# A fused two-layer attention and expert kernel: the close of the third batch's first layer, put behind the layout of the first second-layer batch

## The chip, the cores and the metric

The kernel runs on one core of a Trainium2 chip. The metric is the device time of one launch in microseconds, 506.51 us as the median of three runs (505.43 to 506.56). One more execution was profiled; its own time is 505.28 us, of which the span from the first to the last instruction is 503.5 us.

## The reference, cut to what matters

The input x is 4 batches of 512 tokens of 128 numbers. Two layers are applied, each to a layer norm xn of x.

```python
x = L0_attn_inputs
xn = _layernorm(x, axis=-1)
x = x + _L0_attn_ref(xn, ...) + _L0_ffn_ref(xn, ...)
xn = _layernorm(x, axis=-1)
x = x + _L1_attn_ref(xn, ...) + _L1_ffn_ref(xn, ...)
```

The first layer's attention is linear attention with 16 heads, and it ends with a layer norm of its own:

```python
    x = out + inputs
    mu = x.mean(axis=-1, keepdims=True)
    var = jnp.mean((x - mu) ** 2, axis=-1, keepdims=True)
    return (x - mu) * jax.lax.rsqrt(var + LN_EPS) * gamma + beta
```

Its feed-forward part sends each token to one of 8 experts and adds a shared expert. The second layer is causal softmax attention with 16 query heads and 4 key heads of width 8, with normalised and rotated queries and keys, and a feed-forward part that sends each token to two of 8 experts.

## The kernel before, in words

Everything is on one core, in an order written out by hand for each engine; semaphores join the engines. A batch is four chunks of 128 tokens, and its tile is 128 partitions by 4 chunks by 128.

**First layer.** For each batch b, TensorE forms the products of keys and inputs (line 957), VectorE copies them out (lines 1377 to 1389), TensorE forms the denominators (968), VectorE inverts them and scales the queries (1392 to 1407), and TensorE forms the attention output (1000). VectorE adds the batch's xn to it (1419) and gets the batch's sums in the buffer zt. Then comes the close, finish0 (1349 to 1363): moments of the sums, a reciprocal root by Newton steps on small tiles, standardising in four instructions (1200), times gamma, x plus beta, x plus the result. The 23 expert blocks of the first layer stand between the third and the fourth batch: VectorE forms the third batch's sums, works through the blocks (block_vectors), and closes the third batch right behind them. The fourth batch's sums get their moments at the end of the loop (1428); their roots are taken together with those of the second batch's layer norm, and the fourth batch is closed later, by finish0(B - 1).

**Passing to the second layer.** VectorE's order behind the loop is: the copies of the first batch's query/key/value pieces, a shared-expert addition, the layout of the first batch (pack_norm, pack_rotate, pack_split, pack_lay; "packing" for short), two more shared-expert additions, the layer norm of the second batch, the close of the fourth batch, the layer norm of the third and fourth batch, and then the 16 groups of the second layer's attention. The code counts batches from zero: the fourth batch is number 3, and the second query/key/value product of the second batch is the piece ("qkv", 1, 1).

**What orders the work around it.** Behind each score tile (group, t) TensorE fills at most one further piece, by the table BEHIND (308): the transposed xn of the second batch behind (0, 1), its two query/key/value products behind (0, 2) and (0, 3), the transposed xn of the third and fourth batch behind (1, 2) and (1, 3). All pieces behind the first nine use one bank of the accumulator. A piece is filled only when the one ahead of it has been copied out (1010), and VectorE takes a query/key/value piece at its own place in the same order. GpSimd splits the second layer's expert weights (split_experts, 607) and afterwards scatters the tokens once VectorE has their slots (669). SP and ScalarE issue the other transfers.

**Buffers.** zt holds the sums of whichever batch is at hand. yb holds the outputs of four expert blocks on the way to memory; the first layer's blocks are stored before the fourth batch's sums are formed, and the second layer's blocks write to it much later.

Of the kernel before, what the change touches and what calls it, by code (L numbers as in the profile page):

```python
# [15 lines left out]
B, N = 4, 512  # L16
CPB = N // P
# [34 lines left out]
def den_row(pair, half, part):  # L52

    return 32 * (pair % 4) + 4 * part + 2 * (pair // 4) + half
# [31 lines left out]
def build(nc, x_d, wq_d, wk_d, wvT_d, wfc_d, gamma_d, beta_d, gate_d, shg_d, shu_d, shd_d,  # L86
# [3 lines left out]
    def sb(name, shape, dt=F32):  # L90
        return ctx.enter_context(nc.sbuf_tensor(name, shape, dt))
# [4 lines left out]
    with ctx:  # L96
# [77 lines left out]
        zt = sb("zt", [P, CPB, D])  # L174
# [8 lines left out]
        yb = sb("yb", [P, DEPTH, D])  # L183
# [29 lines left out]
        def bank(i):  # L213
            return ps[:, i, :]
# [286 lines left out]
        def shared_add(v, b):  # L501
            v.wait_ge(shy_ps, b + 1)
            xb4 = x[:, b * CPB:(b + 1) * CPB, :]
            nc.vector.tensor_tensor(xb4, xb4, bank(5 - b % 2).rearrange("p (c d) -> p c d", c=CPB),
                                    ALU.add).then_inc(shy_out, 1)
# [656 lines left out]
        def _(v):  # L1162
            count = [0]

            def tick(ins):
                count[0] += 1
                ins.then_inc(chain, 1)

            def sync():
                v.wait_ge(chain, count[0])  # L1170

            def link(ins):
                tick(ins)
                sync()

            V = nc.vector
# [11 lines left out]
            def moments(src, n, at=0):  # L1188

                for i in range(n):  # L1190
                    tick(V.bn_stats(st[:, at + i, :], src(i)))
                sync()
                for i in range(n):
                    tick(V.bn_aggr(mv[:, at + i, :], st[:, at + i, :]))
                sync()

            def standardise(src, dst, n, at=0, done=None, times=1):

                for i in range(n):
                    last = V.tensor_scalar(dst(i), src(i), mv[:, at + i, 0:1], ny[:, at + i:at + i + 1],  # L1200
                                           ALU.subtract, ALU.mult)
                    if done is not None and i == n - 1:
                        last.then_inc(done, times)
                    else:
                        tick(last)
                sync()
# [5 lines left out]
            def normalise(src, dst, n, done=None, times=1, more=0):  # L1212


                moments(src, n)
                deviations(n + more)
                standardise(src, dst, n, 0, done, times)
# [31 lines left out]
            def take_ranks():  # L1249

                tick(V.tensor_copy(tot[:].rearrange("p c e -> p (c e)"), bank(7)[:, C * E:2 * C * E]))
                return V.tensor_copy(pos[:].rearrange("p c e -> p (c e)"), bank(7)[:, 0:C * E])
# [82 lines left out]
            def layer_norm1(b, m, more=0):  # L1335

                v.wait_ge(shy_out, b + m)
                for q in range(b, b + m):
                    v.wait_ge(gathered[0][q], 16 * CPB)
                xm = x[:, b * CPB:(b + m) * CPB, :]  # L1340
                link(V.tensor_tensor(xm, xm, xs[:, b * CPB:(b + m) * CPB, :], ALU.add))
                normalise(lambda i: x[:, b * CPB + i, :], lambda i: xn[:, b * CPB + i, 0:D], m * CPB, xn_done[1], m,
                          more)


            def chunk_of_zt(i):
                return zt[:, i, :]

            def finish0(b):

                v.wait_ge(y_out, b + 1)
                if b < B - 1:
                    normalise(chunk_of_zt, chunk_of_zt, CPB)
                else:
                    standardise(chunk_of_zt, chunk_of_zt, CPB, CPB)
                if b == 0:
                    v.wait_ge(affine_in, 32)
                g4 = gamma[:].rearrange("p (o d) -> p o d", o=1).broadcast_to([P, CPB, D])
                b4 = beta[:].rearrange("p (o d) -> p o d", o=1).broadcast_to([P, CPB, D])
                xb4 = x[:, b * CPB:(b + 1) * CPB, :]  # L1360
                link(V.tensor_tensor(zt[:], zt[:], g4, ALU.mult))
                link(V.tensor_tensor(xb4, xb4, b4, ALU.add))
                link(V.tensor_tensor(xb4, xb4, zt[:], ALU.add))

            v.wait_ge(pool_set, 2)
            for b in range(B):
                if b == 1:
                    v.wait_ge(ranks, 1)
                    take_ranks().then_inc(ranks_out, 1)
                    v.wait_ge(ranks_out, 1)  # L1370
                v.wait_ge(xk_ps, b + 1)
                if b >= 1:
                    v.wait_ge(den_ps, b)
                    v.wait_ge(xkT_ps, b)
                for k in range(3):
                    u0, m = 3 * k, min(3, PAIRS - 3 * k)
                    src = bank(4 + k)[:, 0:m * (D + 1)].rearrange("p (u n) -> p u n", u=m)
                    for par in range(2):
                        rows = slice(DK * par, DK * par + DK)
                        for first4 in (True, False):  # L1380
                            us = [u for u in range(u0, u0 + m) if (u < 4) == first4]
                            if us:
                                c0 = den_row(us[0], par, 0) % 32
                                sums = src[rows, us[0] - u0:us[-1] - u0 + 1, D:D + 1].broadcast_to([DK, len(us), 3])
                                tick(V.tensor_copy(ksB[rows, us[0]:us[-1] + 1, c0:c0 + 9:4], sums))
                    last = V.tensor_copy(xk[:, u0:u0 + m, :], src[:, :, 0:D])
                    if k < 2:
                        tick(last)
                last.then_inc(xk_out, 1)
                sync()  # L1390
                v.wait_ge(den_ps, b + 1)
                link(V.tensor_scalar(dsb, bank(7), DEN_EPS, None, ALU.add))
                link(V.reciprocal(rr, dsb))

                part = const[:, K_PART:K_PART + 2]
                link(V.tensor_copy(mid[:], rr))
                link(V.scalar_tensor_tensor(out=dsb, in0=mid[:], scalar=part[:, 0:1], in1=rr,
                                            op0=ALU.mult, op1=ALU.add))
                link(V.tensor_copy(mid[:], dsb))
                link(V.scalar_tensor_tensor(out=rr, in0=mid[:], scalar=part[:, 1:2], in1=dsb,  # L1400
                                            op0=ALU.mult, op1=ALU.add))
                if b >= 1:
                    v.wait_ge(bc_ps, 8 * b)
                V.tensor_copy(rd3[:], rr).then_inc(rd3_set, 1)
                for u in range(PAIRS):
                    v.wait_ge(bc_ps, 8 * b + u + 1)
                    V.tensor_tensor(QT[:, b % 2, u, :], QT[:, b % 2, u, :], bank(6 + u % 2), ALU.mult).then_inc(qs_set, 1)  # L1407
                if b == 0:
                    v.wait_ge(lg_out, 1)
                    choose(0)  # L1410
                if b == 1:
                    place(0)
                    V.tensor_tensor(xs[:], xn[:, :, 0:D], score[:].rearrange("p (c o) -> p c o", o=1).broadcast_to([P, C, D]),  # L1413
                                    ALU.mult).then_inc(xs_set, 1)
                if b == B - 1:
                    shared_add(v, 0)
                    layer_norm1(0, 1)
                v.wait_ge(y_ps, b + 1)
                V.tensor_tensor(zt[:], bank(4).rearrange("p (c d) -> p c d", c=CPB),
                                xn[:, b * CPB:(b + 1) * CPB, 0:D], ALU.add).then_inc(y_out, 1)  # L1420
                if b + 1 == BLOCKS0_AHEAD:
                    block_vectors(v, 0)
                if b < B - 1:
                    finish0(b)
                else:

                    v.wait_ge(y_out, B)
                    moments(chunk_of_zt, CPB, CPB)

            def take_qkv(b, i):  # L1430

# [126 lines left out]
            shared_add(v, 3)  # L1558
            layer_norm1(1, 1, CPB)
            finish0(B - 1)  # L1560
            layer_norm1(2, 2)
            for gi in range(GROUPS):
                b, g = divmod(gi, G1)
# [53 lines left out]
```

## Time and profile before

| what | before |
|---|---|
| median of three runs | 506.51 us |
| the profiled execution's own time | 505.28 us |
| its span | 503.5 us |
| mean granted TensorE clock | 0.939 of 2.4 GHz |
| TensorE, VectorE, ScalarE, GpSimd busy | 83%, 64%, 47%, 28% of the span |

The page gives busy time by engine and the chain of work that ended last, followed back from the end: each piece of it is what released the next. The timeline lists instructions by start time, with the idle time ahead of each in brackets and what ended it. PE is TensorE, DVE VectorE, ACT ScalarE, POOL GpSimd. In the span the third batch's close runs from 199.63 to 206.72 us, the packing of the first batch ends near 272, and the fourth batch's close ends near 282.

### The profile page before, as it was taken

How to read it: one execution, taken by the hardware profiler on the slowest of the kernel's cores; microseconds unless marked ns; L12 is line 12 of the kernel's file. 1: busy time of each engine (PE TensorE's matmuls, PEld its weight loads, DVE VectorE, ACT ScalarE, POOL GpSimd, SP SyncE). 2: the span in 40 equal slices, each digit the busy share in tenths (PEclk: the TensorE clock that was granted, in tenths of full speed). 3: DMA queues.
4: the chain of work that ended last, by engine and by line, in shares of the span. 5: the costliest groups of instructions: out<-in, count | busy, mean ns of one | idle time of the engine just before them, and what ended most of it. 6: DMA issues, size and time to landing. Idle time of an engine off the chain costs nothing.

```text
span 503.5 us, 9694 instructions
## 1 busy us (share of the span) xinstructions
PE 416.5 (83%) x3289; PEld 293.7 (58%) x3289; DVE 322.4 (64%) x946; ACT 238.2 (47%) x385; POOL 141.2 (28%) x135
## 2 busy tenths in 40 slices
PE   0897999999997998986603689886969999899995
PEld 0777769669674765866502345443548887555443
DVE  5941484789722665789799988685788777400072
ACT  2361340430524553251003655864766666589883
POOL 1200000005713000688285000277700000077700
PEclk9997999999998999999955778998999999999999
DMA  8990000000100221001700000011112323122212
GB/s 258 363 370 1 1 0 1 2 0 28 54 27 21 75 78 48 22 21 30 265 0 1 0 2 1 12 53 53 50 47 75 86 82 87 40 54 55 53 38 59
DMA packets 37672, 31.65 MB, mean 63 GB/s; under 512 B 4224, under 2 KB 35328, under 8 KB 37376
## 3 DMA queue, kind: packets, MB, share of 16 engines
q1 hardware_dynamic: 31616, 22.20, 13.9%
q0 software_dynamic: 3072, 6.30, 4.4%
q10 hardware_dynamic: 2944, 2.59, 1.7%
q8 instruction: 28, 0.46, 0.4%
q14 instruction: 12, 0.10, 0.1%
HBM read 18.75 MB, written 12.32 MB: 62 GB/s over the span
## 4 chain that ended last, share of the span: by engine, by line
PE 60%; DVE 28%; ACT 5%; issue 3%; DMA 2%; ACTq 0%; DVEq 0%
PE ps L824 7%; PE ps L1077 6%; PE ps L474 6%; PE ps L457 6%; PE ps L451 4%; PE ps L1059 4%; PE ps L957 3%; PE ps L1062 3%; PE ps L1000 3%; PE ps L466 3%; DMA arenaA<-in_wfc 2%; DVE arenaB L1484 2%; DVE arenaA L1407 2%; PE ps L968 2%; PE ps L444 2%
## 5 line engine op out<-in xcount | busy, mean ns | idle before, releaser
L801 ACT ACTIVATE arenaA<-ps 128x1024 f32<-128x1024 f32 x80 | 80.1, 1034 | 35.4 <-PE ps L1062 35.1
L629 POOL DMA_INDIRECT xs<-sorted_y,slot x32 | 31.2, 975 | 126.5 <-DMA sorted_y<-yb 117.8
L715 ACT ACTIVATE arenaA<-ps 128x1024 f32<-128x1024 f32 x32 | 32.8, 1025 | 70.0 <-PE ps L824 70.0
L1077 PE MATMUL ps<-arenaA,arenaC 128*32 128x256 f32 (+2 forms) x640 | 50.1, 410 | 0.0
L623 POOL DMA_INDIRECT sorted_x<-xn,slot x32 | 32.0, 1000 | 61.7 <-DVE slot L1297 52.2
L522 DVE TENSOR_TENSOR act<-sg,ps 128x256 f32<-128x256 f32 x62 | 26.1, 421 | 34.0 <-ACT sg L394 33.1
L474 PEld LDWEIGHTS ps<-experts,aT 128*128 128x128 f32 x248 | 34.7, 190 | 20.1 <-issue 18.9
L623 POOL DMA_INDIRECT sorted_x<-xs,slot x16 | 15.7, 984 | 105.4 <-DVE xs L1413 100.8
L474 PE MATMUL ps<-experts,aT 128*128 x248 | 39.1, 280 | 2.5 <-ACT aT L398 2.5
L824 PE MATMUL ps<-high,low 128*128 128x512 f32 x144 | 39.2, 411 | 0.0
L1059 PE MATMUL ps<-arenaA 64*128 64x512 bf16 (+3 forms) x256 | 33.7, 323 | 5.3 <-ACT arenaA L706 2.5
L394 ACT ACTIVATE sg<-ps 128x256 f32<-128x256 f32 x62 | 23.8, 384 | 23.7 <-PE ps L451 11.8
L702 ACT ACTIVATE arenaA<-ps 128x1024 bf16<-128x1024 bf16 x16 | 16.2, 1026 | 37.5 <-PE ps L1039 37.2
L398 ACT ACTIVATE aT<-ps 128x256 f32<-128x256 f32 x62 | 23.8, 384 | 21.3 <-PE ps L466 21.3
L957 PE MATMUL ps<-xn,arenaA 128*128 128x129 f32 x256 | 32.2, 291 | 1.7 <-DVE lg L1333 1.0
L1039 PE MATMUL ps<-identb,arenaB 128*128 128x128 bf16 x128 | 11.7, 249 | 25.6 <-DVE arenaB L1484 24.7
L957 PEld LDWEIGHTS ps<-xn,arenaA 128*128 128x128 f32 x256 | 31.7, 206 | 1.9 <-issue 1.9
L1062 PE MATMUL ps<-maskb,identb 128*128 128x128 bf16 x256 | 29.9, 233 | 0.0
L824 PEld LDWEIGHTS ps<-high,low 128*128 128x128 f32 x144 | 26.6, 189 | 5.6 <-issue 0.2
L1000 PEld LDWEIGHTS ps<-arenaB,arenaA 128*128 128x128 f32 x256 | 29.1, 192 | 0.3
L1000 PE MATMUL ps<-arenaB,arenaA 128*128 128x128 f32 x256 | 29.2, 275 | 0.0
L524 DVE TENSOR_TENSOR act<-act,ps 128x256 f32<-128x256 f32 x62 | 26.1, 421 | 2.1
(198 smaller groups left out, 848.4 us busy)
## 6 DMA issues: line engine op xcount, KB each, us to landing
experts<-in_experts SPq DMA_DIRECT2D x2, 3072.0 KB, 14.5
xb<-sorted_x SPq DMA_DIRECT2D x62, 64.0 KB, 1.8
sorted_y<-yb SPq DMA_DIRECT2D x62, 64.0 KB, 1.6
sorted_x<-zero SPq DMA_DIRECT2D x1, 2496.0 KB, 23.8
sorted_x<-zero SPq DMA_DIRECT2D x1, 1472.0 KB, 16.7
x<-in_x SPq DMA_DIRECT2D x4, 256.0 KB, 6.2
out_x<-x SPq DMA_DIRECT2D x4, 256.0 KB, 2.3
const<-in_const ACTq DMA_DIRECT2D x1, 640.0 KB, 10.6
```

The costliest lines, as they stand in the source:

```text
L457: out = nc.tensor.matmul(bank(2 + t % 2), x_part[:, t % 2, :].bitcast(F32R), w[:].bitcast(F32R)[:, bass.ds(at[t], GU)], start=first, stop= ...
L474: last = nc.tensor.matmul(bank(6 + t % 2)[:, 0:D], aT[:, t % 2, a * P:(a + 1) * P], experts[:, bass.ds(at[t] + (down0 + a * D), D)], start ...
L623: pool.indirect_dma_start(out=xs_dr[l][:, :], out_offset=bass.IndirectOffsetOnAxis(slot[l + k][:, c:c + 1], 0), in_=src(c), in_offset=None ...
L629: pool.indirect_dma_start(out=dst(c), out_offset=None, in_=y_dr[l][:, :], in_offset=bass.IndirectOffsetOnAxis(slot[l + k][:, c:c + 1], 0)) ...
L715: nc.scalar.activation(dst, pair_banks(n), fn).then_inc(unit_out, 1)
L801: nc.scalar.activation(pT[:, n % 4, :].rearrange("p (a n) -> p a n", a=2), pair_banks(n), ACT.Exp, scale=float(1.0 / np.sqrt(np.float32(HD ...
L824: out = nc.tensor.matmul(dst, lhs.bitcast(F32R), rhs.bitcast(F32R), start=first, stop=last)
L957: last = nc.tensor.matmul(dst, Ks[:, i, u * P:(u + 1) * P], xn[:, b * CPB + i, :], start=(i == 0), stop=(i == CPB - 1))
L1000: last = nc.tensor.matmul(bank(4)[:, i * D:(i + 1) * D], QT[:, b % 2, u, i * P:(i + 1) * P], kvw[:, u, :], start=(u == 0), stop=(u == PAIR ...
L1059: nc.tensor.matmul(banks[:, bk, col:col + w], kT[rows, b % 2, g, kc * P:(kc + 1) * P], qT[rows, b % 2, h // 2, kc * P:N], start=(col == 0) ...
L1062: last = nc.tensor.matmul(banks[:, bk, col:col + P], identb[:], maskb[:], start=False, stop=(hh, kc, bk, col) in TILES[t][-2:])
L1077: last = nc.tensor.matmul(bank(4 + gi % 2)[VW * hh:VW * hh + VW, q0:q1], v9[:, b * CPB + kc, g, :], pT[:, (gi * NT + t) % 4, c0:c0 + q1 - q0],
```

## The change

The fourth batch's sums go to yb in place of zt, so that zt keeps the third batch's sums. The third batch is no longer closed behind the first layer's expert blocks; it is closed behind the fourth batch, ahead of the layer norm of the third and fourth batch. No instruction is added or dropped, and the shapes are as before.

```diff
+            def sums_of(b):
+                return yb if b == B - 1 else zt
 
             def finish0(b):
+
+                zt = sums_of(b)
+
+                def chunk_of_zt(i):
+                    return zt[:, i, :]
...
                 v.wait_ge(y_ps, b + 1)
-                V.tensor_tensor(zt[:], bank(4).rearrange("p (c d) -> p c d", c=CPB),
+                V.tensor_tensor(sums_of(b)[:], bank(4).rearrange("p (c d) -> p c d", c=CPB),
                                 xn[:, b * CPB:(b + 1) * CPB, 0:D], ALU.add).then_inc(y_out, 1)
                 if b + 1 == BLOCKS0_AHEAD:
                     block_vectors(v, 0)
-                if b < B - 1:
+                if b < B - 2:
                     finish0(b)
-                else:
-
+                elif b == B - 1:
                     v.wait_ge(y_out, B)
-                    moments(chunk_of_zt, CPB, CPB)
+                    moments(lambda i: yb[:, i, :], CPB, CPB)
...
             layer_norm1(1, 1, CPB)
             finish0(B - 1)
+            finish0(B - 2)
             layer_norm1(2, 2)
```

## Rows read from the trace of the kernel before

**Rows 1.** The page: busy us, share, count by engine; then the chain's shares.

```profile
PE 416.5 (83%) x3289; PEld 293.7 (58%) x3289; DVE 322.4 (64%) x946; ACT 238.2 (47%) x385; POOL 141.2 (28%) x135
...
PE 60%; DVE 28%; ACT 5%; issue 3%; DMA 2%; ACTq 0%; DVEq 0%
PE ps L824 7%; PE ps L1077 6%; PE ps L474 6%; PE ps L457 6%; PE ps L451 4%; PE ps L1059 4%; PE ps L957 3%; PE ps L1062 3%; PE ps L1000 3%; PE ps L466 3%; DMA arenaA<-in_wfc 2%; DVE arenaB L1484 2%; DVE arenaA L1407 2%; PE ps L968 2%; PE ps L444 2%
```

**Rows 2.** VectorE's timeline: start us, us, instruction, out<-in, [idle us before <-releaser].

```profile
199.42 0.29 DVE L530 COPY yb<-ps 128x128 f32<-128x128 f32 x1 [1.25 <-PE ps L474]
199.63 0.86 DVE L1191 BATCH_NORM_STATS2 st<-zt 128x6 f32<-128x128 f32 x4
...
203.33 1.22 DVE L1200 TENSOR_SCALAR zt<-zt,mv,ny 128x128 f32<-128x128 f32 x4
...
206.03 0.69 DVE L1363 TENSOR_TENSOR x<-x,zt 128x512 f32<-128x512 f32 x1
207.54 0.37 DVE L1385 COPY ksB<-ps 64x9 f32<-64x9 f32 x2 [0.82 <-PE ps L957]
```

**Rows 3.** TensorE's timeline, the fourth batch's products.

```profile
200.07 7.38 PE L957 MATMUL ps<-xn,arenaA 128*128 128x129 f32 x64 [0.69 <-DVE yb L530]
```

**Rows 4.** The chain in order of time, 255 to 375: start us, us, what.

```profile
281.50 0.70 DVE x L1363
282.23 1.23 DVE x L1341
```

**Rows 5.** The timeline of all engines, 262 to 300.

```profile
287.13 0.40 PE L1062 MATMUL ps<-maskb,identb 128*128 128x128 bf16 x4
...
290.78 0.28 DVE L1438 COPY arenaC<-ps 128x32 f32<-128x32 f32 x2
...
291.11 1.65 PE L1029 MATMUL ps<-wqkv,arenaA 128*128 128x192 f32 x4 [3.59 <-DVE arenaC L1438]
...
293.67 1.02 ACT L801 ACTIVATE arenaA<-ps 128x1024 f32<-128x1024 f32 x1 [5.08 <-PE ps L1062]
```

**Rows 6.** VectorE's timeline, the second batch's close.

```profile
117.37 0.87 DVE L1191 BATCH_NORM_STATS2 st<-zt 128x6 f32<-128x128 f32 x4
...
123.75 0.69 DVE L1363 TENSOR_TENSOR x<-x,zt 128x512 f32<-128x512 f32 x1
```

**Rows 7.** VectorE's timeline, the first layer norm of the second layer.

```profile
228.16 0.87 DVE L1191 BATCH_NORM_STATS2 st<-x 128x6 f32<-128x128 f32 x4
...
237.46 0.68 DVE L1419 TENSOR_TENSOR zt<-ps,xn 128x512 f32<-128x512 f32 x1
```

**Rows 8.** GpSimd's timeline over the whole span.

```profile
210.53 1.28 POOL L655 TENSOR_TENSOR arenaA<-arenaC,arenaB 128x512 f32<-128x512 f32 x1 [2.99 <-ACT arenaB L746]
...
268.99 2.10 POOL L619 COPY experts<-experts 128x2048 f32<-128x2048 f32 x1
323.29 1.04 POOL L623 DMA_INDIRECT sorted_x<-xn,slot  x1 [52.20 <-DVE slot L1297]
```

**Rows 9.** Stretches: length, busy us of each engine (instructions), granted clock, DMA.

```profile
287.53:291.11 3.58, 0.00 (x0) 0.00 (x0) 3.39 (x16) 1.02 (x1) 0.00 (x0) 0.74 0.00 0
291.11:295.40 4.29, 4.29 (x24) 1.98 (x24) 2.53 (x7) 1.02 (x1) 0.00 (x0) 0.50 0.00 2
295.40:302.00 6.60, 6.60 (x76) 3.26 (x76) 6.05 (x19) 5.24 (x7) 0.00 (x0) 0.95 0.01 2
```

**Rows 10.** Waits, 291 to 373: who waited for whom, us, times, longest.

```profile
DVE arenaB L1433 <- PE ps L1029: 14.7, 5, 4.4
```

**Rows 11.** The timeline of VectorE: packing of the first, then the second batch.

```profile
252.94 1.69 DVE L1468 TENSOR_TENSOR arenaB<-arenaB 128x640 f32<-128x640 f32 x1
...
265.45 5.91 DVE L1484 COPY arenaB<-arenaB 128x1536 bf16<-128x1536 bf16 x3
...
301.89 0.82 DVE L1468 TENSOR_TENSOR arenaB<-arenaB 128x640 f32<-128x640 f32 x1
...
306.05 1.36 DVE L1484 COPY arenaB<-arenaB 128x1536 bf16<-128x1536 bf16 x3
```

More of the change, by code:

```diff
@@ L1343, in layer_norm1 @@
                           more)
-            def chunk_of_zt(i):
-                return zt[:, i, :]
+            def sums_of(b):
+                return yb if b == B - 1 else zt
             def finish0(b):
+                zt = sums_of(b)
+                def chunk_of_zt(i):
+                    return zt[:, i, :]
                 v.wait_ge(y_out, b + 1)
```

## The prediction, made before the changed kernel was run

> **What bounds the kernel now.** I read the page first: its busy table and its chain shares [rows 1]. TensorE is busy for 83% of the span, VectorE for 64%, and the chain that ended last is 60% TensorE and 28% VectorE. GpSimd does not appear in it, and its DMA share of 2% is the first load of the program. So the span is a baton passed between TensorE and VectorE, and work on VectorE costs time exactly where VectorE holds the baton. The change moves one block of VectorE work, the close of the third batch's first layer ("the close" below: moments, reciprocal root, standardise, times gamma, plus beta, into x). I therefore ask of two places who holds the baton: where the close is now, and where it will be.
>
> The old place is read in VectorE's timeline [rows 2]. The last copy of the expert blocks starts at 199.42, the close runs from 199.63 to 206.03 + 0.69 = 206.72, and the next VectorE instruction, the first copy of the fourth batch's products, starts at 207.54 after 0.82 us of idling for TensorE's line 957. TensorE's timeline shows why: the 64 passes of these products run from 200.07 for 7.38 us, to 207.45 [rows 3]. Here TensorE holds the baton, and the close lies wholly beside it.
>
> The new place is read in the chain in order of time [rows 4, 5]. It runs through VectorE without a gap: the fourth batch's close ends at 281.50 + 0.70, the layer norm of the third and fourth batch starts at 282.23 with its addition, and at 291.11 TensorE takes over with the second query/key/value product of the second batch. The timeline of all engines shows what the others do in that stretch [rows 5]: TensorE's last work ends at 287.13 + 0.40 = 287.53, it idles 3.59 us, and it is released by VectorE's copy that ends at 290.78 + 0.28 = 291.06. ScalarE idles 5.08 us for the same reason, one step further on. So VectorE alone sets the time at which TensorE and ScalarE resume.
>
> **The change part by part.**
>
> *Removed from the old place.* The close takes 206.72 - 199.63 = 7.09 us there. It was hidden by TensorE's 7.38 us, which start 0.36 us after VectorE's last copy ends (199.71 against 200.07) and need nothing of the close. Taking the close away leaves VectorE idle from 199.71 to about 207.54 in place of 0.82 us. Saving: 0. Bounds: at most the bit by which the products run faster with VectorE quiet; the trace has no quiet sample, so I bound it by the copy's own start after the products' end, 207.54 - 207.45 = 0.1 us. A loss has no cause here, since no instruction is added. I take 0.
>
> *Added at the new place.* The same instructions are queued between 282.19 and 282.23. Their cost is the same 7.09 us plus one gap of 0.04, 7.13 us. The second batch's close, also beside a busy TensorE, took from 117.37 to 123.75 + 0.69 = 124.44, 7.07 us [rows 6]. I take 7.1 us. The wait at its head is for a sum that was ready long before (the third sum is formed ahead of the blocks), so it costs 0. Queued behind it are the layer norm of the third and fourth batch, the copies of the second batch's first query/key/value piece, and the second batch's whole packing. TensorE waits for the copies, with all its score tiles behind that in order; ScalarE's exponentials wait for the score tiles. Nothing covers the 7.1 us: TensorE was idle already. TensorE's wait should become 3.59 + 7.1 = 10.7 us, ScalarE's 5.08 + 7.1 = 12.2 us.
>
> The upper bound for this term is the close run beside GpSimd's elementwise work. The like work for the first batch (moments to standardise, without the three last instructions) ran beside it from 228.16 to 237.46, 9.30 us [rows 7]; in the old place the same part took 203.33 + 1.22 - 199.63 = 4.92 us [rows 2]. So that neighbour adds 4.4 us. But GpSimd ends its split of the experts at 268.99 + 2.10 = 271.09 and starts its next work at 323.29 [rows 8], so at 282 to 290 it is silent and I add nothing. The lower bound is the 7.07 above.
>
> *The other buffer.* The fourth batch's sums go to yb, which has the shape of zt, and the same four moments and four standardise instructions read it; the buffer's stores were finished before these sums exist. Cost 0, since the instruction count and shapes are unchanged.
>
> *Downstream.* From 291.11 TensorE, ScalarE and VectorE all start 7.1 us later. For the shift to shrink, something must bind later that doesn't move along. GpSimd's scatter at 323.29 waits for slots that VectorE computes, so it moves too [rows 8]. The page's chain has no transfer but the first load [rows 1]. I take the whole shift.
>
> *TensorE's clock.* It stood at 0.74 on average over the 3.59 us of idling and at 0.50 (1.2 GHz) for the first 4.29 us of work after it [rows 9]. A longer idle meets the same low level at its end, so I take 0. Bounds: the restarted stretch run at 2.4 GHz would save half of 4.29, 2.1 us; as much again at 1.2 GHz would add 2.1 us.
>
> Sum: -0 + 7.1 + 0 = +7.1 us, 1.4%. On the profiled execution's own 505.28 us that gives 512.4; on the median of the three runs, 506.51, it gives 513.6. Two of the four executions known are near 505.4 and two near 506.5, so I take 513.3, nearer the median.
>
> **The rivals.**
>
> *Taken up behind (not slower).* VectorE idles 14.7 us in five waits for TensorE's line 1029 between 291 and 373 [rows 10]. If TensorE were not held at 287.53 by VectorE's copies, these idles would swallow all 7.1 us and the time would stay at 506.5. It decides from the point where the copies of the second batch's first piece gate TensorE's next fill. Against it: TensorE restarts 0.05 us after those copies end [rows 5]. 5%.
>
> *A better meeting with GpSimd.* The first batch's packing runs beside GpSimd's split of the experts and is slow there: from 252.94 to 265.45 + 5.91 = 271.36, 18.42 us, against 301.89 to 306.05 + 1.36 = 307.41, 5.52 us, for the second batch [rows 11], a factor of 3.3. If the removal let VectorE reach the packing earlier against the split, each microsecond would give back 3.3. The time would be unchanged at 7.1 / 3.3 = 2.1 us earlier. Against it: the copies at 207.54 waited for TensorE, not for the close; the close's end left 0.82 us of room. If all of that room came forward it would give 0.82 x 3.3 = 2.7 us, a time of 510.6. 4%. The Trainium skill's page GPSIMD Engine Reference, section Specifications, says that GpSimd shares its SBUF interfaces with VectorE and collides with instructions that read two SBUF inputs or run in a two-port mode. By that rule the close, nearly all of such instructions, should be slowed and be slowing wherever GpSimd works. The trace agrees with it for elementwise work (the factor 3.3), not for the indirect gathers at the old place, beside which the close kept its 7.09 us. By it the move would also free GpSimd there.
>
> That last effect is worth nothing on rows: GpSimd's product at 210.53 had been idle 2.99 us for ScalarE [rows 8].
>
> *The clock.* The longer idle keeps TensorE at 1.2 GHz for as long again: +2.1, 515.4. For it: the fall is shown by an idle of only 3.59 us. Against: after it the clock was back at 0.95 from 295.40 to 302.00 [rows 9]. 8%.
>
> *Contention at the new place.* +4.4 us, 517.7; it needs GpSimd at work between 271 and 323. 3%.
>
> **How the numbers follow.** My forecast, 513.3, has 80%. Its own range is 7.0 to 7.2 us on either base with about a microsecond of the spread of runs, 511.9 to 514.8. The range given, 511.0 to 515.6, takes in the clock's bounds and most of the better meeting; it leaves out the case taken up behind, the contention, and tails. A change under 0.3% (1.5 us) can't be told from none here. Within it lies the case taken up behind, 5%; faster needs a better meeting of over 2.5 us, 2%; slower has 93%.
>
> **What would show it.** VectorE idle for about 7.8 us before the first copy of the fourth batch, which still starts near 207.5; everything up to 282 at the same times; the close at 282.2 to 289.3; TensorE's idle before the second batch's second product (line 1029) near 10.7 us, its restart at 298.2; the scatter's first row near 330.4; the block stage and the tail as long as before. I am wrong if the fourth batch's copies start earlier than 207, if TensorE's restart moves by clearly less than 7 us, or if a later stretch of the span is shorter or longer by more than 1 us.

## The result and the profile after

The changed kernel takes 510.69 us as the median of ten runs (509.1 to 512.9). The kernel before, measured ten times, takes 504.69 us (502.22 to 506.56). The ratio is 1.0131, 95% interval 1.0108 to 1.0154: slower by 6.6 us, interval 5.5 to 7.8; the two medians themselves differ by 6.0. The forecast was +7.1 us. Its absolute figure, 513.3, was 2.6 us too high, and the median lies 0.3 us under the low end of the range, because the forecast stood on 506.51 us, the median of three runs, and ten runs of the kernel before gave 504.69.

The profiled execution of the changed kernel has a span of 508.6 us against 503.5. Its VectorE timeline at the old place answers [rows 2] (start, length, instruction, idle time before it in brackets):

```profile
197.42 0.29 DVE L530 COPY yb<-ps 128x128 f32<-128x128 f32 x1 [1.25 <-PE ps L474]
205.49 0.38 DVE L1390 COPY ksB<-ps 64x9 f32<-64x9 f32 x2 [7.78 <-PE ps L957]
```

and TensorE's timeline there answers [rows 3]:

```profile
198.07 7.38 PE L957 MATMUL ps<-xn,arenaA 128*128 128x129 f32 x64 [0.69 <-DVE yb L530]
```

The close is gone, VectorE idles 7.78 us, and the first copy starts 7.42 us after the start of TensorE's products, where it was 7.47 us. The products take 7.38 us in both. Nothing was saved. Both rows stand 2.0 us earlier than before; that has another cause, told below.

At the new place the timeline of all engines answers [rows 4] and [rows 5]:

```profile
279.57 0.69 DVE L1368 TENSOR_TENSOR x<-x,yb 128x512 f32<-128x512 f32 x1
...
280.30 0.87 DVE L1191 BATCH_NORM_STATS2 st<-zt 128x6 f32<-128x128 f32 x4
...
285.30 0.40 PE L1062 MATMUL ps<-maskb,identb 128*128 128x128 bf16 x4
...
286.61 0.69 DVE L1368 TENSOR_TENSOR x<-x,zt 128x512 f32<-128x512 f32 x1
287.33 1.23 DVE L1341 TENSOR_TENSOR x<-x,xs 128x1024 f32<-128x1024 f32 x1
...
296.22 1.65 PE L1029 MATMUL ps<-wqkv,arenaA 128*128 128x192 f32 x4 [10.52 <-DVE arenaC L1442]
...
298.77 1.03 ACT L801 ACTIVATE arenaA<-ps 128x1024 f32<-128x1024 f32 x1 [12.01 <-PE ps L1062]
```

The close stands between the fourth batch's (on yb) and the layer norm's first addition, from 280.30 to 287.33, 7.03 us. TensorE's idle grew from 3.59 to 10.52 us, ScalarE's from 5.08 to 12.01, each by 6.93. From the start of the fourth batch's products to the second product of the second batch it was 291.11 - 200.07 = 91.04 us before and is 296.22 - 198.07 = 98.15 now: +7.11 us. I call this distance the stretch below. From the second product to the end of the span it is 508.6 - 296.22 = 212.4 us, as it was before (503.5 - 291.11 = 212.4). So the whole change of this execution is +7.1 us in the stretch and -2.0 us ahead of it.

Stretches with the granted clock answer [rows 9] (length, busy us of TensorE, its weight loads, VectorE, ScalarE, GpSimd, then the clock):

```profile
285.70:296.22 10.52, 0.00 (x1) 0.01 (x1) 9.85 (x44) 1.02 (x1) 0.00 (x0) 0.59 0.00 0
296.22:300.51 4.29, 4.29 (x24) 1.97 (x24) 2.53 (x7) 1.03 (x1) 0.00 (x0) 0.50 0.01 2
300.51:307.00 6.49, 6.49 (x72) 3.17 (x68) 5.95 (x18) 5.14 (x7) 0.00 (x0) 0.95 0.01 3
```

TensorE restarts at 1.2 GHz and has full speed again after as much work as before; the three times longer idle cost no further clock in this execution.

### The profile page after: what moved, and what is told of

It reads as the page before. It is cut to its first block, busy times and chain, and to the rows that moved or that the text cites. A ratio compares the mean times of both kernels' runs of the same rounds, so it can differ in the third digit from the quotient of the medians.

```text
span 508.6 us, 9690 instructions
## 1 busy us (share of the span) xinstructions
PE 413.8 (81%) x3285; PEld 292.4 (57%) x3289; DVE 322.2 (63%) x946; ACT 238.3 (47%) x385; POOL 141.2 (28%) x135
## 4 chain that ended last, share of the span: by engine, by line
PE 61%; DVE 28%; ACT 5%; issue 3%; DMA 2%; ACTq 0%; DVEq 0%
PE ps L824 9%; PE ps L1077 6%; PE ps L474 6%; PE ps L457 6%; PE ps L451 4%; PE ps L1059 4%; PE ps L957 3%; PE ps L1062 3%; PE ps L1000 3%; PE ps L466 3%; DMA arenaA<-in_wfc 2%; DVE arenaB L1488 2%; DVE nt L1184 2%; DVE arenaA L1412 2%; PE ps L968 2%
## 5 line engine op out<-in xcount | busy, mean ns | idle before, releaser
L957 PE MATMUL ps<-xn,arenaA 128*128 128x129 f32 x256 | 31.1, 284 | 1.6 <-DVE lg L1333 0.9
L957 PEld LDWEIGHTS ps<-xn,arenaA 128*128 128x128 f32 x256 | 30.5, 200 | 1.8 <-issue 1.8
## 6 DMA issues: line engine op xcount, KB each, us to landing
const<-in_const ACTq DMA_DIRECT2D x1, 640.0 KB, 10.5
```

The source lines that it names most:

```text
L957: last = nc.tensor.matmul(dst, Ks[:, i, u * P:(u + 1) * P], xn[:, b * CPB + i, :], start=(i == 0), stop=(i == CPB - 1))
```

## The experiments

Theory: the close was free at the old place and costs its length at the new one, because VectorE's line from the first batch's packing to the second batch's sets the time. Rivals: the close was partly paid at the old place; the other buffer costs something; the loss hangs on one gate, the copies of the second batch's pieces; the loss is one of clock. Two runs (e6 and e8) follow from the theory: if that line sets the time, whatever shortens it is a gain.

**e1, no close.** From the kernel before:

```diff
-                if b < B - 1:
+                if b < B - 2:
                     finish0(b)
-                else:
-
+                elif b == B - 1:
```

> The kernel before with the third batch's close left out altogether (its normalised attention output is missing from the result). My theory: at the old place the close cost nothing, because VectorE waited for TensorE's products there anyway; so the time is that of the kernel before within 0.3 us, VectorE idles about 7.8 us before the first copy of the fourth batch's products, and TensorE's idle ahead of the second batch's second query/key/value product stays at 3.6 us. Rival, the close was partly paid at the old place, by a slower run of TensorE's products beside it or a later copy: 1 us or more faster than before, and the price at the new place is then above the difference of the two kernels. Rival, the freed 7 us let VectorE meet GpSimd better: 2 us or more faster.

Measured: ratio 0.9999 (0.9968 to 1.0030), 505.39 against 504.76 us. VectorE's timeline shows the same idle as the changed kernel's:

```profile
208.26 0.38 DVE L1385 COPY ksB<-ps 64x9 f32<-64x9 f32 x2 [7.78 <-PE ps L957]
```

The copy starts 7.42 us after the products (200.84). So 27 VectorE instructions taken out of the kernel change nothing, and the price of the change lies wholly at the new place. The interval of about 1.5 us either way leaves no room for the second rival's gain of 2 us. The first rival's gain of 1 us or more it would not exclude by itself; that the copy starts only 0.05 us sooner after the products does.

One expectation missed: TensorE's idle ahead of the second product is 2.86 us and not 3.6, and the stretch is 292.81 - 200.84 = 91.97 us, 0.93 longer than in the kernel before:

```profile
242.75 2.31 PE L1029 MATMUL ps<-wqkv,arenaA 128*128 128x192 f32 x8
...
292.81 1.65 PE L1029 MATMUL ps<-wqkv,arenaA 128*128 128x192 f32 x4 [2.86 <-DVE arenaC L1438]
```

The first batch's products (L1029, 8 passes) took 2.31 us at a granted clock of 0.63; in the kernel before they took 1.47 us at 1.00, and so they did in the changed kernel, where the close is gone from there too. VectorE's copies behind them come 43.54 us after the start of the fourth batch's products in place of 42.56. So one stretch of a trace also carries about a microsecond of the clock.

**e2, the buffer alone.** From the changed kernel:

```diff
-                if b < B - 2:
+                if b < B - 1:
                     finish0(b)
-                elif b == B - 1:
+                else:
...
-            finish0(B - 2)
```

> The changed kernel with the third batch's close put back to its old place; the fourth batch's sums still use the other buffer. My theory: the buffer costs nothing, so the time is that of the kernel before within 0.3 us. Rival, the other buffer costs something (a wait for its stores, a slower access): slower by up to the 6 us measured for the whole change.

Measured: 1.0004 (0.9983 to 1.0025). Its trace has

```profile
200.09 7.38 PE L957 MATMUL ps<-xn,arenaA 128*128 128x129 f32 x64 [0.69 <-DVE yb L530]
...
291.11 1.65 PE L1029 MATMUL ps<-wqkv,arenaA 128*128 128x192 f32 x4 [3.20 <-DVE arenaC L1442]
```

The stretch is 291.11 - 200.09 = 91.02 us, to 0.02 us that of the kernel before. The buffer costs nothing.

**e3, the close twice at the old place.** From the kernel before:

```diff
                     finish0(b)
+                    if b == B - 2:
+                        finish0(b)
```

> The kernel before with the third batch's close done twice in a row at the old place (the second on the output of the first, so the third batch's part of the result differs). My theory: the cover there is TensorE's 7.38 us of products, of which the first close uses all but 0.8 us; the second close of 7.1 us therefore shows nearly whole, VectorE's first copy of the fourth batch starts 6.3 us later against the products' start, and the time is 6.3 us above the kernel before. Rival, the old place has further room behind it (TensorE's shared-expert products at its next wait take up the lateness): 0 to 3 us.

Measured: 1.0223 (1.0180 to 1.0266), 9 to 13 us slower, where 6.3 was expected. The trace is of its fastest execution, 510.88 us; the others took 514.79 us and more, and what they paid beyond it is not shown. Its timeline shows what the sum left out (VectorE's and GpSimd's rows, then TensorE's):

```profile
210.37 1.65 DVE L1362 TENSOR_TENSOR x<-x,beta 128x512 f32<-128x512 f32 x1
212.05 1.63 DVE L1363 TENSOR_TENSOR x<-x,zt 128x512 f32<-128x512 f32 x1
213.72 0.37 DVE L1385 COPY ksB<-ps 64x9 f32<-64x9 f32 x2
...
210.21 1.27 POOL L655 TENSOR_TENSOR arenaA<-arenaC,arenaB 128x512 f32<-128x512 f32 x1 [4.64 <-ACT arenaB L746]
211.55 1.59 POOL L657 TENSOR_TENSOR arenaA<-arenaA,arenaB 128x512 f32<-128x512 f32 x1
...
198.10 9.02 PE L957 MATMUL ps<-xn,arenaA 128*128 128x129 f32 x64 [0.69 <-DVE yb L530]
...
216.47 3.64 PE L968 MATMUL ps<-arenaA,ksB 128*32 128x512 f32 x16 [6.60 <-DVE arenaB L1386]
...
298.80 1.65 PE L1029 MATMUL ps<-wqkv,arenaA 128*128 128x192 f32 x4 [3.20 <-DVE arenaC L1440]
```

The denominators in the kernel before:

```profile
210.28 1.92 PE L968 MATMUL ps<-arenaA,ksB 128*32 128x512 f32 x16
```

The first copy comes 213.72 - 198.10 = 15.62 us after the products' start, 8.15 later than before: 6.3 as expected and 1.85 because the second close ran into GpSimd's products, beside which its additions took 1.65 us in place of 0.69. (The fourth batch's products took 9.02 us here, at a granted clock of 0.76 from 198 to 205, but they ended well before the second close.) Then TensorE, idle for 6.6 us, restarts at 1.2 GHz, and the denominators (L968) take 3.64 us at a granted clock of 0.50 in place of 1.92 at 1.00. The stretch is 298.80 - 198.10 = 100.70, 9.66 us longer. So the old place covers one close and not two, as the theory says, and what overruns the cover there pays twice more, for the meeting with GpSimd and for the clock.

**e4, the copies first.** From the changed kernel:

```diff
             finish0(B - 2)
+            take_qkv_early = [(0, 2), (0, 3)]
+            for at in take_qkv_early:
+                take_piece(BEHIND[at])
             layer_norm1(2, 2)
...
-                    if (gi, t) in BEHIND:
+                    if (gi, t) in BEHIND and (gi, t) not in take_qkv_early:
```

> The changed kernel with VectorE's copies of the second batch's two query/key/value pieces put between the third batch's close and the layer norm of the third and fourth batch. My theory of the cause, that TensorE is held by what stands on VectorE ahead of these copies: TensorE's idle ahead of its second product shrinks from 10.5 us to about 2.5, it then waits about 3 us for the layer norm at the third batch's transposes, and some 4 to 5 us of the loss come back, unless VectorE's packing of the second batch, which ends when it did, binds at the transposes behind it; then 3 to 5 us stay lost. I expect 2 to 5 us below the changed kernel, 1 to 4 us above the kernel before. Rival, VectorE's total work between 244 and 313 sets the time and not the order: no change against the changed kernel, 6 us above the kernel before.

Measured: 513.64 us, 1.0180 (1.0136 to 1.0224), no better than the changed kernel. The waits of 268 to 330 show where TensorE's time went (who waited for whom, us, times, longest):

```profile
PE ps L1029 <- DVE arenaC L1442: 4.7, 1, 4.7
...
PE ps L1039 <- DVE lg L1506: 2.5, 1, 2.5
```

and its timeline has

```profile
300.26 0.63 PE L1016 MATMUL ps<-const,xn 128*128 128x128 f32 x4 [2.50 <-DVE xn L1200]
...
315.29 0.28 DVE L1506 COPY lg<-ps 128x128 f32<-128x128 f32 x1
```

The first wait fell from 10.5 to 4.7 us as the theory of the gate would have it, but two more waits for VectorE took its place, 2.50 us for the layer norm and 2.53 for the logits: 9.8 us in all where the changed kernel has one of 10.5. VectorE's copy of the logits, behind the second batch's packing, comes 315.29 - 199.51 = 115.78 us after the products' start; in the changed kernel it comes 313.86 - 198.07 = 115.79 us after. VectorE does the same work in either order and TensorE meets its end at one gate or at the next. My expectation of 2 to 5 us back fell, and the rival of it stands. Why e4's median is even 3 us above the changed kernel's stays open (the intervals overlap); the profiled execution, 511.87 us, is its fastest.

**e5, a third of the dose.** From the changed kernel:

```diff
-                if b < B - 2:
-                    finish0(b)
+                if b < B - 1:
+                    finish0(b, second=b < B - 2)
...
-            finish0(B - 2)
+            finish0(B - 2, first=False)
```

where the first part is moments, roots and standardising, the second the last three instructions.

> The changed kernel with the third batch's close cut in two: moments, roots and standardising stay at the old place (4.9 us there), only the last three instructions (times gamma, plus beta, into x; 3 x 0.69 us and gaps, 2.2 us) go to the new place. Theory that VectorE's line from the layout to the second batch's packing sets the time, microsecond for microsecond: 2.2 us above the kernel before, 4.9 us below the changed kernel, TensorE's idle ahead of the second product 5.8 us. Rival, the loss hangs on a threshold (a longer idle, the clock): all of the 6.6 us, or none.

Measured: 508.68 us, 1.0100 (1.0069 to 1.0130), 3.5 to 6.6 us slower, more than the 2.2 expected. Its trace has the expected dose:

```profile
291.80 1.65 PE L1029 MATMUL ps<-wqkv,arenaA 128*128 128x192 f32 x4 [5.74 <-DVE arenaC L1445]
```

TensorE's idle is 5.74 us (5.8 expected) and the stretch 291.80 - 198.47 = 93.33 us, +2.29; at the third batch's first product, at 327.35 where the kernel before has 326.50, it is +2.45. The times alone would not exclude the rival's whole 6.6 us, which is the end of their interval; the trace does. The rest of the time is seen only in the mean granted clocks of the runs: its six have 0.920 to 0.934, the kernel before has 0.920 to 0.949 over its runs. At the same 0.930 and 0.931, e5 takes 507.71 and 507.80 us and the kernel before (0.930) 505.07 to 505.50, 2.5 us apart. So the dose is as expected in the trace, and the few executions at like clock fit it; they prove little by themselves, since at one clock, 0.942, the kernel before took 502.13 to 505.76 us. Whether these runs had a low clock by chance or because of the edit is not settled.

**e9, the close beside GpSimd's split.** From the changed kernel:

```diff
             for step in pack_steps:
+                if step is pack_lay:
+                    finish0(B - 2)
                 step(0)
...
-            finish0(B - 2)
```

> The changed kernel with the third batch's close put between the splitting and the laying out of the first batch's packing, where GpSimd's expert split stands beside it until 271. If what stands there is slowed whatever it is: the close takes 10 to 11 us in place of 7.1, but the layout behind it comes after GpSimd's end and takes 1.4 us in place of 5.9; 5.5 to 6 us above the kernel before, a little below the changed kernel's 6.6. If the close is not slowed there: 2.6 us above the kernel before. If only the close is slowed and the layout too: 9 us or more.

Measured: 1.0132 (1.0099 to 1.0164), 5.0 to 8.3 us slower. Its timeline:

```profile
261.40 0.87 DVE L1191 BATCH_NORM_STATS2 st<-zt 128x6 f32<-128x128 f32 x4
...
264.80 2.18 DVE L1184 SCALAR_TENSOR_TENSOR nt<-ny,nv 128x4 f32<-128x4 f32 x1
...
267.03 1.91 POOL L619 COPY experts<-experts 128x2048 f32<-128x2048 f32 x1
...
268.99 0.16 DVE L1184 SCALAR_TENSOR_TENSOR nt<-ny,nv 128x4 f32<-128x4 f32 x1
270.17 1.12 DVE L1200 TENSOR_SCALAR zt<-zt,mv,ny 128x128 f32<-128x128 f32 x4
...
273.50 1.36 DVE L1488 COPY arenaB<-arenaB 128x1536 bf16<-128x1536 bf16 x3
...
294.63 1.65 PE L1029 MATMUL ps<-wqkv,arenaA 128*128 128x192 f32 x4 [2.73 <-DVE arenaC L1442]
```

The close takes 273.50 - 261.40 = 12.1 us there in place of 7.1, more than the 10 to 11 expected, and the layout behind it 1.36 us in place of 5.91 [rows 11]. The same instruction on a tile of 128x4 takes 2.18 us beside GpSimd and 0.16 after it has ended, so the price there does not go with the size of VectorE's instruction. The stretch is 294.63 - 198.10 = 96.53 us, +5.5, within the 5.5 to 6 of the first theory; the times can't tell that from the changed kernel's +7.1. That the sum came out is in part luck: what stands ahead of the close ended 261.40 - 198.10 = 63.30 us after the products, where the layout of the kernel before started 265.45 - 200.07 = 65.38 us after them, and these 2.1 us made up for the longer close. In either place VectorE pays for GpSimd's elementwise work beside it.

**e6, ScalarE takes GpSimd's plain copies.** From the kernel before:

```diff
-                    nc.gpsimd.tensor_copy(high[:, cols].bitcast(F32R), experts[:, cols]).then_inc(experts_high, 1)
...
-                nc.gpsimd.tensor_copy(places, downs).then_inc(experts_set, 1)
...
                 if piece == ("tr", 0, 0):
+                    sc.wait_ge(sh_act, 2 * B)
+                    sc.wait_ge(experts_in[1], 16)
+                    quarter = E * GU // 4
+                    for i in range(4):
+                        cols = slice(i * quarter, (i + 1) * quarter)
+                        nc.scalar.activation(high[:, cols].bitcast(F32R), experts[:, cols], ACT.Copy).then_inc(experts_high, 1)
...
+                    if (gi, t) == (2, 0):
+                        sc.wait_ge(experts_low, 4)
...
+                        nc.scalar.activation(places, downs, ACT.Copy).then_inc(experts_set, 1)
```

> The kernel before with GpSimd's five plain copies of the expert split (four casts of 1.3 us and one copy of 2.1 us) done by ScalarE, which idles 33 us there; GpSimd keeps the four subtractions. Theory of the meeting with GpSimd: VectorE's packing of the first batch runs at a third of its speed while GpSimd works beside it, 252.9 to 271.1; with GpSimd's stretch cut from 18.2 to 11 to 13 us, the packing ends 3.5 to 5 us earlier and the time falls by as much (0.7 to 1.0%). Rival, VectorE is slowed only by the subtractions, and the casts cost it nothing: less than 1 us.

Measured: 501.55 against 505.21 us, 0.9934 (0.9906 to 0.9963), 1.9 to 4.7 us faster. Its timeline:

```profile
252.93 3.90 ACT L785 ACTIVATE high<-experts 128x1024 fp32r<-128x1024 f32 x4 [13.86 <-DMA experts<-in_experts]
252.97 0.82 DVE L1474 TENSOR_TENSOR arenaB<-arenaB 128x640 f32<-128x640 f32 x1
253.83 0.49 DVE L1478 CAST arenaB<-arenaB 128x640 bf16<-128x640 f32 x1
254.13 10.72 POOL L613 TENSOR_TENSOR low<-experts,high 128x1024 fp32r<-128x1024 f32 x4 [11.61 <-ACT high L785]
254.36 2.87 DVE L1479 TENSOR_TENSOR arenaB<-arenaB 128x640 f32<-128x640 f32 x1
257.26 2.51 DVE L1480 CAST arenaB<-arenaB 128x640 bf16<-128x640 f32 x1
...
265.24 1.36 DVE L1490 COPY arenaB<-arenaB 128x1536 bf16<-128x1536 bf16 x3
...
286.35 1.65 PE L1035 MATMUL ps<-wqkv,arenaA 128*128 128x192 f32 x4 [2.79 <-DVE arenaC L1444]
```

GpSimd is at work for 10.7 us in place of 18.2. Of two casts of the same shape, the one that VectorE starts before GpSimd does takes 0.49 us and the one beside it 2.51 us. The layout starts after GpSimd's end and takes 1.36 us. The stretch is 286.35 - 200.08 = 86.27 us, 4.8 shorter, within the 3.5 to 5 expected and not the rival's less than 1; 4.55 of it is the layout.

**e8, that and three additions in an idle place.** Three of VectorE's additions (about 0.7 us each) move into its wait ahead of the first query/key/value product; the first two parts of the edit take them out of their old places:

```diff
-                xm = x[:, b * CPB:(b + m) * CPB, :]
-                link(V.tensor_tensor(xm, xm, xs[:, b * CPB:(b + m) * CPB, :], ALU.add))
+                q0 = {0: 0, 1: None, 2: B - 1}[b]
+                if q0 is not None:
+                    xm = x[:, q0 * CPB:(b + m) * CPB, :]
+                    link(V.tensor_tensor(xm, xm, xs[:, q0 * CPB:(b + m) * CPB, :], ALU.add))
...
-                link(V.tensor_tensor(xb4, xb4, b4, ALU.add))
+                if b < B - 1:
+                    link(V.tensor_tensor(xb4, xb4, b4, ALU.add))
...
+            x3 = x[:, (B - 1) * CPB:B * CPB, :]
+            link(V.tensor_tensor(x3, x3, beta[:].rearrange("p (o d) -> p o d", o=1).broadcast_to([P, CPB, D]), ALU.add))
+            for q in (1, 2):
+                v.wait_ge(gathered[0][q], 16 * CPB)
+                xq = x[:, q * CPB:(q + 1) * CPB, :]
+                link(V.tensor_tensor(xq, xq, xs[:, q * CPB:(q + 1) * CPB, :], ALU.add))
             v.wait_ge(sh_act, 2 * B)
             for piece in FIRST:
```

> The kernel before with ScalarE's share in the expert split as in the run above, and with three of VectorE's additions (plus beta of the fourth batch, plus the routed output of the second and of the third) moved from its line behind the layout into its wait of 3.2 us for the first query/key/value product. Theory that VectorE's line sets the time: 2.0 us more than the run above, together 5 to 7 us faster than the kernel before. Rival, the additions at the new place delay the copies of the first products: no gain over the run above.

Measured: 496.68 against 505.21 us, 0.9855 (0.9828 to 0.9882), 6 to 8.7 us faster than the kernel before. In its timeline the wait that held the additions is still a wait, and TensorE's idle ahead of the second product is nearly gone:

```profile
238.69 1.42 DVE L1565 TENSOR_TENSOR x<-x,xs 128x512 f32<-128x512 f32 x2
...
241.07 0.42 DVE L1442 COPY arenaB<-ps 128x256 f32<-128x256 f32 x1 [0.96 <-PE ps L1035]
...
282.76 0.92 PE L1035 MATMUL ps<-wqkv,arenaA 128*128 128x192 f32 x4 [0.82 <-DVE arenaC L1447]
```

The stretch is 282.76 - 198.47 = 84.29 us, 6.75 shorter than in the kernel before and 1.98 shorter than in e6, where 2.0 were expected. The medians of e8 and e6 lie 4.9 us apart, but at like clock (0.943 and 0.942) e8 took 496.31 and 496.42 us and e6 498.24 and 498.46, 2 us apart. TensorE's clock did not fall in the short idle: it was granted 1.00 from 282.76 to 287.00 (0.78 on average behind that, to 302.50), and the second product took 0.92 us, in place of 1.65 us at 0.50 in e6. This version beats both kernels.

## Why the prediction was right, and where not

*Old place: right.* The saving was worked out as 0 from the products' 7.38 us beside the close's 7.09. e1 shows it by itself: with the close left out, the time is unchanged.

*New place: right.* 7.1 us were added to VectorE's line, 7.11 came out in the stretch, and TensorE's idle became 10.52 where 10.7 was written. The cause I gave for its full price was too narrow: I named the copies of the second batch's pieces as the gate. e4 cut TensorE's wait there from 10.5 to 4.7 us and got nothing back, since the layer norm and the packing on VectorE bind TensorE a few microseconds later. So the rival "taken up behind", which was to be decided at that gate, found no room behind it either.

*Buffer: right* (e2).

*Downstream: right.* The 212.4 us behind the restart are the same. GpSimd's scatter started at 328.36 after 323.29; less the 2.0 us of the earlier start that is +7.07.

*The better meeting with GpSimd: right that it didn't happen here; its price was not tested.* In the changed kernel the first batch's layout starts 263.53 - 198.07 = 65.46 us after the fourth batch's products and takes 5.92 us; before it was 65.38 and 5.91. The rival's price of 3.3 us for each microsecond supposes that GpSimd's split stays where it is. In e3, where VectorE comes 8 us later, the split too starts later, 258.93 - 198.10 = 60.83 us after the products in place of 252.91 - 200.07 = 52.84, so there the meeting moved along. Nor is the slowing one factor: e3's additions took 2.4 times as long beside GpSimd, e6's cast 5.1 times, e9's close 1.7 times. The Trainium skill's GPSIMD Engine Reference, section Specifications, has GpSimd share its SBUF interfaces with VectorE and collide with its two-input and two-port instructions. The trace agrees with it in e6, where a two-input instruction of VectorE (128x640) takes 2.87 us beside GpSimd's subtractions against 0.82 before them. That the close is "nearly all" of such instructions is not shown: in the trace 11 of its 27 read one tensor, and no run shows in which mode those ran.

*The clock: right at the restart, wrong for the base.* The restart at 1.2 GHz lasted as long as before. What I had said would be the same, "everything up to 282", stood 2.0 us earlier, and the base of 506.51 us was 1.8 us above what ten runs gave. The rows of 152 to 175, where nothing was changed, show the granted clock, before and then after:

```profile
152.00:175.00 23.00, 20.14 (x93) 12.69 (x92) 9.79 (x28) 12.52 (x35) 5.02 (x4) 0.93 0.17 49
```

```profile
152.00:175.00 23.00, 19.88 (x99) 12.87 (x98) 11.02 (x31) 13.44 (x38) 5.03 (x4) 1.00 0.19 55
```

Of the 2.0 us, 0.6 had come by 151 (the third batch's sums start at 150.56 in place of 151.12) and 1.4 came between there and the products; a clock lower by 0.07 over these 23 us is worth some 1.6 us, an estimate from the two rows. That is the step that missed: choosing a base "nearer the median" of three runs, where ten gave 504.69 us. The clock of those three is not on record; that it was the clock that put them high is argued from the two profiled executions and from the later runs, not shown.

## What to carry to other kernels

Before moving work, ask of both places which engine's wait ends last there: work beside another engine's 7.4 us is free, and the same work on the line that the others wait for costs its whole length. When a gate is removed and nothing comes back, look for the next gate on the same engine: here VectorE's sum of work bound, and what helped was less of it (e8) or the same work done faster (e6). What runs beside a slow instruction is as good a lever as the instruction: here GpSimd's plain copies on an idle ScalarE gave back 0.7%, and with three additions moved into a wait 1.5%.

## What the runs showed of the hardware

The time of one and the same kernel goes in part with its mean granted TensorE clock: over its runs, the kernel before took 507.77 to 508.34 us in the four executions at 0.920 and 503.54 to 504.06 us in the three at 0.949. It is not the clock alone: at 0.942 the same kernel took 502.13 to 505.76 us. Differences of 1 to 2 us, as in e5 and e9, are read better in one stretch of the trace than from a few medians, and even that stretch was 0.93 us longer in e1 at a lower clock.
